# Bias ahead of its product, maxima ahead of a wait, and a turned choice between two units, in a twelve-stage tower

## The edit

The constant bias of the lattice's output projection is added first, for both chains and before the wait for the lattice's sum, by one product with a broadcast right operand instead of two; two fillers that stood there go. In the windowed attention the first maxima are taken before the wait for the scales, and GpSimd makes both tiles' scales of chain 0 before those of chain 1. In the experts of layer 1 the chosen experts are transposed between chain 0's and chain 1's first products, and ScalarE copies them between the two chains' hidden units. Nine counts of fillers change.

```diff
@@ gpsimd, the scales of the queries
-                        for t in TILES:
-                            for c in CH:
+                        for c in CH:
+                            for t in TILES:
                                 q_scales(t, c, 0, 4)
@@ tensor, banded()
                     if s == 0:
-                        if c == 0:
-                            hold(2, 2)
                         pe.wait_ge(q_sq, due(q_sq, 5 + c))
                         variances(c, 2, 8, bank(c, 3)[:, T:T + 12])
@@ tensor, ahead of the lattice
                 n = TURN["L0_ffn_in"]
-                hold(0, 22)
+                hold(0, 25)
...
                 last.then_inc(p_turned, 1)
-                hold(0, 4)
+                hold(0, 2)
                 for x in range(2 * LT + 1):
...
                 lattice_spread(2).then_inc(lattice_all, 1)
-                hold(0, 2)
+                for c in CH:
+                    mm(tv(bank(c, 2)[:, 256:256 + 2 * D]), xT[c][D:D + 1, 0:P],
+                       w("L0_out")[D:D + 1, :].unsqueeze(1).to_broadcast([1, 2, D]), start=True, stop=False)
                 for c in CH:
                     pe.wait_ge(lattice_out, due(lattice_out, c + 1))
                     for t in TILES:
-                        o = bank(c, 2)[:, 256 + t * D:256 + (t + 1) * D]
-                        mm(o, latT[c][:, t * P:(t + 1) * P], out_twice[:], start=True, stop=False)
-                        last = mm(o, xT[c][D:D + 1, t * P:(t + 1) * P], w("L0_out")[D:D + 1, :], start=False, stop=True)
+                        last = mm(bank(c, 2)[:, 256 + t * D:256 + (t + 1) * D], latT[c][:, t * P:(t + 1) * P], out_twice[:],
+                                  start=False, stop=(t == 1))
                     last.then_inc(proj_ready, 1)
 
-                features("L1_attn_in", xn, busy=20)
+                features("L1_attn_in", xn, busy=18)
@@ tensor, the experts of layer 1
-                features("L1_ffn_in", xn, rest=3, busy=10)
+                features("L1_ffn_in", xn, rest=3, busy=12)
                 project(TURN["L1_ffn_in"], xT, wide("L1_router"))
-                for c in CH:
+
+                def units(c):
                     for k4 in range(4):
                         last = mm(bank(c, k4 // 2)[:, (k4 % 2) * T:(k4 % 2 + 1) * T],
                                   wide("L1_W1")[:, k4 * P:(k4 + 1) * P], xT[c][:])
                     last.then_inc(q_proj, 1)
+
+                units(0)
                 for c in CH:
                     pe.wait_ge(f1_sel, due(f1_sel, c + 1))
                     for t in TILES:
                         last = turn(bank(c, 3)[0:32, t * P:(t + 1) * P], sel[c][:, t, 0:32])
                     last.then_inc(f1_turned, 1)
+                units(1)
@@ tensor, fillers ahead of layers 2 and 3
-                features("L2_ffn_in", [xd[c][:].rearrange("p t a d -> p t (a d)") for c in CH], P, busy=11)
+                features("L2_ffn_in", [xd[c][:].rearrange("p t a d -> p t (a d)") for c in CH], P, busy=13)
-                features("L3_qkv_in", xc, busy=22)
+                features("L3_qkv_in", xc, busy=25)
-                features("L3_moe_in", [xd[c][:].rearrange("p t a d -> p t (a d)") for c in CH], P, busy=10)
+                features("L3_moe_in", [xd[c][:].rearrange("p t a d -> p t (a d)") for c in CH], P, busy=11)
@@ scalar, the experts of layer 1
-                for c in CH:
+                def units_kept(c):
                     act.wait_ge(q_proj, due(q_proj, nth(2, c)))
                     a(pT[c][:], banks2(c, 0).rearrange("p a b -> p (a b)"), ACT.Relu).then_inc(f1_hid, 1)
+
+                units_kept(0)
                 for c in CH:
                     act.wait_ge(f1_turned, due(f1_turned, c + 1))
                     a(mTb[c][:], bank(c, 3)[0:32, 0:T], ACT.Copy).then_inc(f1_maskTb, 1)
+                units_kept(1)
+                for c in CH:
                     a(mT[c][:], bank(c, 3)[0:32, 0:T], ACT.Copy).then_inc(f1_maskT, 1)
@@ vector, banded(), bias(s, c)
-                        if s == 0:
-                            dve.wait_ge(scales_ready, due(scales_ready, 3 + c))
-                        if s == 2:
-                            dve.wait_ge(scales_ready, due(scales_ready, 6 + 2 * c))
                         dve.wait_ge(at_scores, due(at_scores, nth(s, c)))
                         for t, (at, wd) in enumerate(((0, P), (P, T))):
                             last[c] = done(v.tensor_reduce(mx[c][:, 2 * t:2 * t + 2], ps[:, 4 * c:4 * c + 2, at:at + wd],
                                                            AX.X, ALU.max))
+                        if s == 0:
+                            dve.wait_ge(scales_ready, due(scales_ready, 2 + 2 * c))
+                        if s == 2:
+                            dve.wait_ge(scales_ready, due(scales_ready, 6 + 2 * c))
                         after(last[c])
```

More of the change, by code:

```diff
@@ L441, in _, with tv @@
         def _(pe):
+            def tv(ap):
+                return ap.rearrange("p (t f) -> p t f", t=2)
             def mm(o, l, r, start=True, stop=True, **k):
```

## The program it belongs to

```python
h = _L0_tok_ref(x, ...)                                # token table
h = h + _L0_attn_ref(_layernorm(h), ...)               # attention along the edges of a graph
h = h + _L0_ffn_ref(_layernorm(h), ...)                # lattice experts
h = h + _L1_attn_ref(_layernorm(h), ...)               # 16 query heads, window of 128
h = h + _L1_ffn_ref(_layernorm(h), ...)                # one of 32 experts a token
h = h + _L2_attn_ref(_layernorm(h), ...)
h = h + _L2_ffn_ref(_layernorm(h), ...)
h = h + _L3_attn_ref(_layernorm(h), ...)
h = h + _L3_ffn_ref(_layernorm(h), ...)                # rotary attention, and 2 of 8 experts

# _L0_ffn_ref, its end
lattice_out = jnp.einsum('bske,bsk->bse', xW, scores)
proj = jnp.einsum('bsd,ed->bse', lattice_out, out_w) + out_b
h = x + proj
# ... a layer norm of h is returned

# _L1_attn_ref
q = _rmsnorm(_rope(q), q_norm_w)
k = _rmsnorm(_rope(k), k_norm_w)
scores = jnp.einsum('bqgtd,bqgsd->bqgts', q, k) * scale
scores = jnp.where(mask[None, None, None], scores, NEG)
attn = jax.nn.softmax(scores, axis=-1)
out = jnp.einsum('bqgts,bqgsd->bqgtd', attn, v)

# _L1_ffn_ref
logits = xf @ router_w.T + router_b
idx = jnp.argmax(logits, axis=-1)
h = jax.nn.relu(jnp.einsum('nd,ndh->nh', xf, jnp.take(W1, idx, axis=0)) + jnp.take(b1, idx, axis=0))
out = jax.nn.relu(jnp.einsum('nh,nhd->nd', h, jnp.take(W2, idx, axis=0)) + jnp.take(b2, idx, axis=0))
```

## The kernel as it stood

| what | before |
| --- | --- |
| measured time, median of 3 | 1199.86 us |
| the profiled execution: its own time, its span | 1203.26 us, 1201.4 us |
| mean granted TensorE clock | 0.983 |
| busy: PE, DVE, ACT, POOL | 91%, 64%, 43%, 13% |
| chain that ended last: PE, DVE, ACT, POOL | 61%, 24%, 6%, 6% |
| length of one pass (from one pass's scales to the next one's) | 283.45 us |
| granted clock of 158 to 166 us and of 214 to 222 us | 0.79, 0.79 |

### Profiler output for the unedited kernel

One profiled execution on the slowest core, in us unless ns is written; L12 is line 12 of the kernel. 1 busy time (PEld: TensorE's weight loads), 2 busy tenths in 40 slices (PEclk: granted clock), 3 DMA queues, 4 the chain that ended last, 5 costly groups with the idle time before them and its releaser, 6 DMA issues.

```text
span 1201.4 us, 21115 instructions
## 1 busy us (share of the span) xinstructions
PE 1094.5 (91%) x8153; PEld 789.1 (66%) x8153; DVE 768.7 (64%) x2886; ACT 519.9 (43%) x1394; POOL 153.8 (13%) x152
## 2 busy tenths in 40 slices
PE   5899999899899999899889999989989999989987
PEld 4767665677558766576656776666756866657664
DVE  6868677446666678454565777735565767944565
ACT  4824288222543259421442338721253327922144
POOL 1000340001001170000001044000100116000010
PEclk8999999999999999999999999999999999999999
DMA  8005000000001300000000500000000310000000
GB/s 217 2 1 111 1 2 2 1 1 1 1 6 43 68 1 2 1 2 1 1 1 6 110 1 1 1 1 1 1 1 5 71 41 1 1 1 1 1 1 5
DMA packets 6720, 21.49 MB, mean 18 GB/s; under 512 B 3474, under 2 KB 4307, under 8 KB 4828
## 3 DMA queue, kind: packets, MB, share of 16 engines
q1 hardware_dynamic: 6620, 20.15, 7.4%
HBM read 19.10 MB, written 1.05 MB: 17 GB/s over the span
## 4 chain that ended last, share of the span: by engine, by line
PE 61%; DVE 24%; ACT 6%; POOL 6%; issue 2%; DMA 1%; SPq 0%; POOLq 0%; DVEq 0%
PE ps L443 46%; PE ps L447 14%; POOL rstd L408 5%; DVE att L1980 2%; ACT pr L1167 1%; DVE parts L1478 1%; DVE qT L1980 1%; ACT pr L1141 1%; DMA vecs<-in_vecs 1%; DVE xc L1892 1%; DVE mv L1482 1%; ACT pT L1102 1%; DVE xn L1517 1%; DVE att L1778 1%; DVE pT L1829 1%
## 5 line engine op out<-in xcount | busy, mean ns | idle before, releaser
L443 PE MATMUL ps<-pack_early 128*128 128x128 f32 x1952 | 254.2, 281 | 0.2
L443 PEld LDWEIGHTS ps<-pack_early 128*128 128x128 f32 x1952 | 234.2, 194 | 15.1 <-issue 13.4
L408 POOL TENSOR_TENSOR rstd<-st,half 128x2 f32<-128x2 f32 x96 | 69.5, 738 | 943.8 <-DVE st L1485 826.1
L1141 ACT ACTIVATE pr<-ps,nb,exs 128x128 f32<-128x128 f32 (+1 forms) x256 | 127.2, 513 | 8.9 <-DVE nb L1585 8.9
L447 PE MATMUL ps<-pack_early,pr 128*128 128x128 f32 x536 | 81.0, 286 | 15.3 <-DVE pr L1595 7.4
L447 PEld LDWEIGHTS ps<-pack_early,pr 128*128 128x128 f32 x536 | 58.6, 143 | 43.4 <-DVE pr L1595 14.8
L1121 ACT ACTIVATE xT<-ps 64x256 f32<-64x256 f32 (+1 forms) x56 | 21.3, 380 | 143.8 <-PE ps L447 143.7
L1582 DVE TENSOR_REDUCE mx<-ps 128x2 f32<-128x256 f32 (+1 forms) x128 | 65.4, 553 | 25.1 <-PE ps L443 12.7
L443 PE MATMUL ps<-pack_late,xT 128*128 128x64 f32 (+4 forms) x288 | 62.8, 348 | 3.9 <-DVE sm L1786 3.7
L1595 DVE TENSOR_SCALAR pr<-pr,rr 128x128 f32<-128x128 f32 (+1 forms) x256 | 64.6, 316 | 2.3
L443 PE MATMUL ps<-kT,qT 64*128 64x128 f32 (+1 forms) x512 | 61.5, 360 | 0.0
(11 more groups left out here) (335 smaller groups left out, 1994.7 us busy)
## 6 DMA issues: line engine op xcount, KB each, us to landing
att<-prob_by_expert SPq DMA_DIRECT2D x16, 512.0 KB, 8.0
qT<-prob_by_expert SPq DMA_DIRECT2D x8, 512.0 KB, 13.3
pack_late<-in_late SPq DMA_DIRECT2D x1, 2752.0 KB
pack_early<-in_early SPq DMA_DIRECT2D x1, 704.5 KB, 8.1
w<-in_late SPq DMA_DIRECT2D x2, 340.0 KB
pack_early<-in_early SPq DMA_DIRECT2D x1, 544.0 KB
att<-in_ids SPq DMA_DIRECT2D x1, 512.0 KB
prob_by_expert<-prT SPq DMA_DIRECT2D x4, 128.0 KB, 2.2
```

The costliest lines, as they stand in the source:

```text
L408: nc.gpsimd.tensor_tensor(rstd[c][:, 0:2], st[c][:, 2, 0:2], half[:, 0:1].to_broadcast([P, 2]), ALU.pow).then_inc(rstd_ready, 1)
L443: return nc.tensor.matmul(o, l, r, start=start, stop=stop, **k)
L1141: last = a(pr[c][:, 3 * P * e + at:3 * P * e + at + wd], bank(c, e)[:, at:at + wd], ACT.Exp, bias=nb[c][:, 2 * t + e:2 * t + e + 1], scale ...
```

## Timing with the edit

Change in run time: -1.4%.

The kernel after takes 1181.72 us (median of four runs, 1180.57 to 1189.6) against 1199.54 us before (median of four); the ratio is 0.9859, with a 95% interval of 0.9811 to 0.9908. The forecast was 1179 us, range 1168 to 1192. Ratios leave out a run that took over 1.5% longer than the fastest of its kernel, which touches one run of the last experiment.

What follows compares the result with a forecast made beforehand. TensorE bounds the kernel on average, but engine hand-overs set the price where the change acts. Terms 1.45 + 0.45 + 2.0 + 0.9 + 0.5 = 5.3 us a pass, 21 us in four: 1199.9 becomes 1179 us, range 1168 to 1192.

Steps and rivals of the forecast that it cites:

- The bias: Lattice output: adding the bias ahead of the wait brings the second chain's release forward by about 1.45 us a pass.
- Half of the four fillers ahead of the lattice: Ahead of the lattice: four fillers ran 0.89 us with work queued behind them; halving them gives 0.45 us a pass.
- The maxima ahead of the wait: Windowed attention: exponentials start about 1.7 us sooner for chain 0 and 2.0 us for chain 1; 2.0 us a pass taken.
- The choice between the units: Layer 1 experts: the turned choice between the units costs chain 1 alone one copy, worth about 0.9 us a pass.
- 0.5 us more for the clock by the fuller filler ahead: Layer 1 experts: units ran partly at the lower clock; if the fuller filler mends that, 0.5 us a pass.
- The refitted fillers: Changed filler counts: said mostly to fill idle time, with no separate term in the sum.
- the way to the other side: Layer 1 projections: shorter fillers risk three more 1.2 GHz stretches a pass, 1.7 us each, about 1202 us; slower, chance 0.02.

Runs made afterwards that it cites:

- the last experiment: The kernel after with 20 instead of 18 fillers ahead of the layer 1 projections: 1171.76, 1172.55, 1178.04 and 1194.44 us, ratio 0.9783 without the last run.

## Looking back

### Why the prediction was right, and where its terms were off

The main cause of the 18 us is the three shorter hand-overs: the bias ahead of its product, the maxima ahead of the wait for the scales, and the turned choice between two units. With the three moved pieces and the old filler counts the kernel took 1173.09 us against 1197.54 us of the kernel before beside it; with the new filler counts alone it took 1201.23 us, which is 0.35% slower. Each moved piece alone gave something: the bias ahead 1189.34 us (against 1198.38 us), the maxima and scales 1189.8 us and the choice between the units 1191.19 us (both against 1197.54 us).

Of the 24 us of the moved pieces about 16 us are the hand-overs themselves: with stages that have no fall of the clock in them, a pass takes 280.4 us before and 276.4 us with the three moves. The rest fits the falls that went with them. In three of four passes of the kernel before, one fall cost 1.37 us in the windowed attention and another 1.69 us in the experts; the kernel with the three moves had none in any pass.

**The bias, said to be worth 1.45 us a pass: right in kind, too small.** From the first product with the lattice's sum to the second chain's addition 3.01 us became 1.14 us, which is 1.87 us. The sum counted only the four bias products of 0.36 us that leave. The four products that stay also became cheaper: alternating with the bias products they started 0.73 us apart, 0.36 us of it their own, and without them the four take 0.94 us from the first start to that of the work behind them, 0.24 us a product.

**Half of the four fillers ahead of the lattice, said to be worth 0.45 us: wrong, it was worth nothing.** The step that failed was to read a row without idle time behind the fillers as work that was queued and ready. Only its first part was. From the turned choice to the first product with a turned expert took 3.44 us before (97.27 to 100.71) and 3.45 us after (96.17 to 99.62), because VectorE makes one expert block every 0.6 us and TensorE now waits for each.

**The maxima ahead of the wait, said to be worth 2.0 us: right in its steps, too large for what arrives at the end.** The prediction gave 1.7 us to the first chain's exponentials and 2.0 us to the second's. Counted from the first rotated query they start 1.65 us (19.8 to 18.15 us) and 2.1 us (22.2 to 20.1 us) sooner. What the whole attention gains is less at full clock. From the first rotated query to the last exponential, three passes of the kernel before took 66.0 to 66.1 us with a fall of the clock at the start, and the fourth took 64.7 us without one; the kernel with only the moved pieces took 63.5 us in every pass, and the kernel after 63.1 us in the passes without a fall. So the move is worth 1.2 us at full clock, because 0.48 us of the earlier start is given back by the last exponential, and 1.6 us with two fillers at its start taken out as well. Where it also ended a fall it was worth 2.5 us.

**The choice between the units, said to be worth 0.9 us, and 0.5 us more for the clock by the fuller filler ahead: right in size for the move; for the clock the reason is not shown.** From the last exponential to the first masked unit the kernel before took 19.26 us at full clock and 20.95 us with a fall, and the kernel after 18.22 us. The move is worth 1.04 us. The mended clock gave 1.69 us where it came, but two things can each bring it. The choice between the units alone, with the old ten fillers, reached 18.21 us in three passes and had a fall in the fourth (19.87 us). The new filler counts alone took 19.26 us in all four passes, but there the clock fell just behind this stage, and the next one grew from 157.66 to 158.5 us or more. So the filler moves the fall, and a part of its cost comes back.

**The refitted fillers, said mostly to fill idle time: this hid a loss.** With 18 fillers in place of 20 ahead of the layer 1 projections TensorE waited 1.77 us there, and in two of four passes the granted clock then fell (0.66 over 130 to 134 us, a mean of 1.2 and 2.4 GHz), so that the stage from the lattice's sum to the first rotated query took 12.51 and 12.56 us instead of 10.96 us. The prediction named this as the way to the other side and gave it no price in the sum; its price there, three falls of 1.7 us in each of four passes on top of 1179 us, comes to 1199 us, not to the 1202 us that it gave. With 20 fillers put back three runs took 1171.76 to 1178.04 us, and that stage took 10.95 us or less in every pass of the profile; a fourth run, at a mean granted clock of 0.975, took 1194.44 us. The other counts help little: in passes without a fall the kernel after takes 276.0 us and the kernel with old fillers 276.4 us; the difference stands in the windowed attention (45.37 against 44.96 us), where two fillers were taken out.

The sum of 5.3 us a pass met 4.2, 4.3 and 7.4 us in the first three passes of the profile, and 4.4 us where neither kernel has a fall (280.4 to 276.0 us). That the time was right within 3 us is partly luck, because errors cancelled: 0.45 us that was not there, 0.4 us too little for the bias, 0.4 us too much for the maxima, and a clock that gave in some passes and took in others.

The two falls over the projections in the kernel after came behind a wait of 1.77 us; behind 1.32 us, with 20 fillers put back, there was none. The clock behaves here as the Trainium skill has it on the page "TensorE: Matmul & The Clock Gate", Part 1: "the default state is throttled, and activity releases the throttle." The traces agree with it as far as they go. Falls have other beginnings too: in the kernel before, with 20 fillers, two lay over the fillers themselves (from 695.6 and from 978.9 us) and cost that stage 0.04 us. The same section of the Trainium skill calls the number of slow matmuls of one and the same kernel run-variable. The traces agree here too: the four runs of the kernel after had mean granted clocks of 0.981 to 0.991, and passes 1 and 3 of one execution have the same 1.77 us of waiting, while the clock fell only in pass 1.

What stays open is why the falls vanish when the three moves come together. Each move alone still had four to six of them ahead of the last 2 us, and the kernel with all three had none. No run isolated that.

### What to carry to other kernels

Look in the trace for a wait that stands in an engine's program ahead of work which doesn't need it, and move the work in front; here three such moves, with hardly any arithmetic saved, were worth 24 us of 1198, some 16 us by themselves and the rest with stretches at the lower clock that went with them. Where TensorE's idle time is filled with dummy products, measure the refitted counts apart from the change they came with: here two fillers too few took back 1.6 us in a pass where the clock fell, of the 1.87 us that the move beside them gave. Before a filler is called harmful, see whether all of the work behind it was ready, and not only its first instruction. And compare a stage with one at the same clock: an earlier start looks as if it were kept whole when the passes beside it had a fall.

### What the runs showed of the hardware that was not expected

The same wait need not have the same effect on the clock: behind 1.77 us of idle TensorE the record of two transposes took 0.64 us in pass 1 and 0.41 us in pass 3 of the same execution.

Small products that alternate with another kind in one accumulation can cost more than standing together. Four products of 64 columns that alternated with one-row products took 0.36 us each from start to start, and 0.24 us each when they stood together. Whether the change of operand or the accumulation into the same place costs it, no run separates.

Executions differ before the first changed instruction. The lattice's first transposed block started at 98.73 us in the profile of the kernel before, and at 96.49 us with the maxima and scales alone moved and 93.44 us with the choice alone moved, two kernels whose TensorE code up to there is the same. So differences of 1 or 2 us between single executions mean little here. The length of stages inside the trace means more: where the clock is the same, most repeat within 0.05 us, though the stage from the lattice's sum to the first rotated query took 12.82 us in one pass and 12.56 us in the next of one execution without a fall in it.
